# Cross attention in a fused decoder layer: the first attended values are read out ahead of two rotations

## What was changed

In every step but the first, ScalarE reads out the first attended values right behind the two roundings of the turned probabilities, ahead of the third part's rounding (`query(2)`), `middle(i, hf, 1)` and two weight pieces. VectorE does its share of the read-out ahead of `turn(3)`. TensorE's and GpSimd's programs stay as they are, and no instruction is added or removed.

```diff
@@ ScalarE, step2
                 if not first:
                     probs_hi(i - 1, 0)
                     probs_hi(i - 1, 1)
+                    out_hi2(i - 1, 0)
                 query(2)
                 middle(i, hf, 1)
                 next_piece(2)
                 next_piece(3)
-                if not first:
-                    out_hi2(i - 1, 0)
                 query(3)
                 middle(i, hf, 2)
                 query(4)
@@ VectorE, step2
                 if not first:
                     probs_lo(i - 1, 0)
                     probs_lo(i - 1, 1)
+                lo(0)
                 turn(3)
-                lo(0)
                 turn(4)
                 add(0)
                 lo(1)
```

## What the kernel has to compute

```python
x = x + self_attention(layernorm(x))
q = rope(layernorm(x) @ Wq); k = rope(ctx @ Wk); v = ctx @ Wv
attn = softmax(where(mask == 0, -1e9, q @ k.T / sqrt(128)))
x = x + (attn @ v) @ Wo
x = x + int8_ffn(layernorm(x))
```

## The kernel as it stood

| | before |
|---|---|
| median of 3 runs | 849.99 us (846.93 to 852.79) |
| profiled execution: own time, span | 851.11 us, 849.3 us |
| TensorE matmul busy | 738.1 us, 87% |
| VectorE busy | 614.1 us, 72% |
| ScalarE busy | 363.2 us, 43% |
| GpSimd busy | 526.7 us, 62% |
| mean granted TensorE clock | 0.942 |
| chain that ended last | PE 57%, DVE 21%, POOL 9%, issue 8%, ACT 4% |

### Profiler output for the unedited kernel

The page is one execution under the profiler, slowest core; times in us unless marked ns, Lnnn a source line. Parts: engine busy times, 40 slices in busy tenths (PEclk is TensorE's granted clock), DMA queues, the critical chain, the costliest instruction groups (busy, mean ns, idle before and its releaser), DMA issues.

```text
span 849.3 us, 14080 instructions
## 1 busy us (share of the span) xinstructions
PE 738.1 (87%) x5022; PEld 593.3 (70%) x5024; DVE 614.1 (72%) x984; ACT 363.2 (43%) x950; POOL 526.7 (62%) x470
## 2 busy tenths in 40 slices
PE   5769897679589998999999899989989998999683
PEld 5658796567468786877778687777868786787461
DVE  6786879885575866667586667758666775868887
ACT  4577787543342334244233514433342433334322
POOL 3863656756594759458565945866593676557235
PEclk9889999899799999999999999999999999999786
DMA  8000000013122010201201020120102010000002
GB/s 304 2 0 2 2 1 20 25 57 112 54 84 75 1 50 0 74 0 49 74 0 49 0 74 0 49 74 0 49 0 74 0 49 12 0 24 3 1 5 95
DMA packets 9518, 32.80 MB, mean 39 GB/s; under 512 B 1296, under 2 KB 1424, under 8 KB 7056
## 3 DMA queue, kind: packets, MB, share of 16 engines
q1 hardware_dynamic: 9104, 31.37, 10.4%
q0 software_dynamic: 384, 1.05, 0.4%
HBM read 30.32 MB, written 2.10 MB: 38 GB/s over the span
## 4 chain that ended last, share of the span: by engine, by line
PE 57%; DVE 21%; POOL 9%; issue 8%; ACT 4%; DMA 1%; SPq 0%; DVEq 0%; POOLq 0%; ACTq 0%
PE bank L338 15%; PE bank L340 14%; PE bank L339 14%; PE bank L536 5%; POOL rot_sb L1073 4%; DVE o2l_sb L1307 2%; DVE vdl_sb L1297 2%; PE both L565 2%; PE bank L455 2%; DVE pT1l_sb L1363 1%; POOL rest_sb L958 1%; DVE rope_s_sb L1283 1%; DVE rope_s_sb L1282 1%; POOL k2l_sb L958 1%; DVE rot_sb L1290 1%
## 5 line engine op out<-in xcount | busy, mean ns | idle before, releaser
L338 PE MATMUL bank<-woh_sb,o2h_sb 128*128 128x512 f32 x256 | 111.0, 434 | 33.6 <-DVE o2l_sb L1307 33.6
L338 PE MATMUL bank<-xTh_sb,wqh_sb 128*128 128x512 f32 (+1 forms) x320 | 122.5, 383 | 1.3 <-DVE xn_sb L1283 0.7
L340 PE MATMUL bank<-xTh_sb,wql_sb 128*128 128x512 f32 (+1 forms) x320 | 119.3, 373 | 0.0
L339 PE MATMUL bank<-xTl_sb,wqh_sb 128*128 128x512 f32 (+1 forms) x320 | 119.2, 372 | 0.0
L340 PE MATMUL bank<-woh_sb,o2l_sb 128*128 128x512 f32 x256 | 106.8, 417 | 0.0
L339 PE MATMUL bank<-wol_sb,o2h_sb 128*128 128x512 f32 x256 | 105.8, 413 | 0.0
L1313 DVE TENSOR_TENSOR x_sb<-x_sb,bank 128x512 f32<-128x512 f32 x64 | 44.0, 687 | 70.0 <-PE bank L340 69.7
L1096 POOL TENSOR_TENSOR s_sb<-s_sb,rs_sb 128x512 f32<-128x512 f32 x30 | 30.7, 1046 | 99.9 <-DVE rs_sb L1419 99.9
L338 PEld LDWEIGHTS bank<-woh_sb,o2h_sb 128*128 128x128 f32 x256 | 50.6, 198 | 53.6 <-issue 27.3
L674 ACT ACTIVATE q2h_sb<-rot_sb 128x512 bf16<-128x512 f32 x64 | 40.3, 629 | 108.2 <-DVE rot_sb L1290 58.3
L1278 DVE TENSOR_TENSOR rot_sb<-bank,cos_sb 128x512 f32<-128x512 f32 x80 | 55.1, 689 | 38.6 <-PE bank L340 22.9
(11 more groups left out here) (222 smaller groups left out, 2375.5 us busy)
## 6 DMA issues: line engine op xcount, KB each, us to landing
wq_raw_sb<-wq SPq DMA_DIRECT2D x9, 1024.0 KB, 7.1
wo_raw_sb<-wo SPq DMA_DIRECT2D x8, 1024.0 KB, 4.8
wv_raw_sb<-wv SPq DMA_DIRECT2D x9, 256.0 KB, 2.7
wk_raw_sb<-wk SPq DMA_DIRECT2D x9, 256.0 KB, 3.0
x_sb<-x SPq DMA_DIRECT2D x8, 256.0 KB, 7.0
wq_raw_sb<-ctxT SPq DMA_DIRECT2D x2, 1024.0 KB, 4.9
out<-x_sb SPq DMA_DIRECT2D x8, 256.0 KB, 2.0
s_sb<-mask SPq DMA_DIRECT2D x4, 128.0 KB, 5.1
```

The source lines that it names most:

```text
L338: nc.tensor.matmul(o, lhs[0], rhs[0], start=first, stop=False)
L339: nc.tensor.matmul(o, lhs[0], rhs[1], start=False, stop=False)
L340: return nc.tensor.matmul(o, lhs[1], rhs[0], start=False, stop=last)
```

## Timing with the edit

Change in run time: +0.47%.

The changed kernel takes 854.00 us (median of 10 runs, 853.33 to 857.16) against 850.49 us (median of 10 runs, 846.93 to 852.79) for the kernel before, measured beside it: ratio 1.0047, 95% interval 1.0031 to 1.0064. It is slower by about half a per cent, or 3.5 us. The profiled execution took 854.07 us with a span of 852.2 us.

What follows compares the result with a forecast made beforehand. The prediction took TensorE to bound the cross-attention steps; likeliest was a cost of 1.7 us a pair of steps, over 7.5 pairs 13 us more, giving 862 us, range 845 to 878.

Steps and rivals of the forecast that it cites:

- The side: Whole kernel: forecast slower, 862 us; chances: slower by over 1% 0.58, within 1% 0.29, faster by over 1% 0.13.
- The first wait goes: TensorE ahead of the output projection: waits of 2.93 us (splitting step) and 1.31 us (other kind) both removed.
- A new wait of 3.4 us in the splitting step and 2.7 us in the other stands ahead of the third tile: TensorE idles before the third tile, some 3.4 or 2.7 us, until the second attended values are read out.
- The other steps lose 1.3 us each, 3.0 where the clock falls: Steps without weight splitting: fourth rotation ends about 1.3 us later, third tile starts at about 450.1 instead of 448.82.
- The splitting step comes out 0.4 us longer: Weight-splitting step: third tile 1.3 us earlier, but 1.7 us come again if the new idle lowers the clock: +0.4.
- an earlier third tile: Splitting step: TensorE starts the third tile at 411.5 instead of 412.79, 1.3 us won.
- the end of the fourth rotation: VectorE in the splitting step: the fourth rotation still ends at about 408.0 (before: 407.93).
- the strongest way to the other side: Clock never lowered, VectorE's additions less stretched: third tile 2 us earlier in splitting steps, no later in others; 835 us.
- The forecast's sum of 1.7 us for a pair of steps: Likeliest cost of a splitting and another step together, clock lowered in the first and part of the others; 7.5 pairs.

## Review

### Why the prediction missed, and what the change did

The forecast was 862 us, 12 us more than before; 854.0 us was measured, 3.5 us more than the 850.5 of the kernel before. The side was right, the size more than three times too large.

The main cause of the measured outcome: TensorE's wait ahead of the first output tile was exchanged for one nearly as long ahead of the third. The second attended values stood in PSUM early, but ScalarE's read-out of them came behind two roundings that wait for the fourth rotation, and had become the last thing that the third tile waited for. One edit shows it: with the changed kernel's second read-out moved ahead of these two roundings, and the fourth rotation ending where it did, the wait fell from 2.72 to 0.72 us (from 2.35 to 0.34 in the other steps) and one execution took 816.0 us.

With ScalarE's half of the change alone (its early read-out, VectorE in its old order) the kernel took 841.3 us, with VectorE's half alone (its low half ahead of the third rotation, ScalarE as before), in one execution, 880.7; VectorE's half on top of ScalarE's costs the 12.7 us between 841.3 and 854.0. It lets the third tile start only 0.2 us (splitting steps) and 0.55 us (others) later, and takes away the first wait of 1.56 and 0.39 us. But TensorE's idle then comes in one piece, and with it the clock fell in five steps, where ScalarE's half alone had it fall in none. Of the 14.3 us by which the profiled steps 1 to 15 of the two kernels differ, 9.4 lie in these five.

The sum over a stretch that holds the steps 2 to 15, from TensorE alone, first before and then after (length, PE busy, granted clock, DMA share, GB/s):

```profile
271.00:794.30 523.30, 495.16 (x3551) 0.98 0.08 29
```

```profile
271.00:797.50 526.50, 490.72 (x3532) 0.99 0.08 29
```

Length less busy is 28.1 us of idle before and 35.8 us after: 7.6 us more idle. Busy time fell by 4.4 us, as fewer stretches ran at the lower clock. The difference is 3.2 us. Cut exactly at the steps, these fourteen grew by 3.8 us (522.6 to 526.3), and the whole of the two profiled executions by 3.0 (851.1 to 854.1).

Point by point:

- *The first wait goes.* Right: 2.93 and 1.31 us before, none after; the low half was ready ahead of TensorE's need in both kinds of step.
- *A new wait of 3.4 us in the splitting step and 2.7 us in the other stands ahead of the third tile.* Right in place and in what ends it, too long by 0.7 and 0.35 us: 2.72 and 2.35 us.
- *The other steps lose 1.3 us each, 3.0 where the clock falls.* Nearly right on the whole: six of the eight lost 0.95 to 0.98 us, the last 1.32, and one, after 2.38 us of idle, 2.52 with a lowered clock. Their sum of 9.7 us is near 8 x 1.3 = 10.4. The way to it was in part luck: the 1.3 us were to be the later end of the fourth rotation, and this ended only 0.5 us later (23.9 us into the step instead of 23.45). The rest came mostly from the second rounding behind it, which waited 0.40 us for a subtraction of GpSimd and before had waited for nothing.
- *The splitting step comes out 0.4 us longer.* This is the step that failed. It became shorter in all seven: by 1.61 to 1.64 us in three of them, by 0.31 to 0.39 in three, by 0.11 in the first. That is -6.0 us in place of 7 x 0.4 = +2.8. These 8.8 us are the miss of 8 us against 862, but for small differences in the other steps and in rounding.

The forecast had taken 1.3 us off for an earlier third tile and added 1.7 for the clock. Both terms were mis-sized. The smaller is the start of the third tile, and in it the end of the fourth rotation, forecast where it was before. Timelines of the changed kernel, VectorE, then ScalarE, then GpSimd:

```profile
401.00 1.22 DVE L1306 TENSOR_TENSOR o2l_sb<-both,o2h_sb 128x1024 fp32r<-128x1024 f32 x1 [2.03 <-ACT o2h_sb L674]
...
404.30 1.06 DVE L1289 TENSOR_TENSOR rot_sb<-rot_sb,rope_s_sb 128x512 f32<-128x512 f32 x1
...
407.56 0.77 DVE L1289 TENSOR_TENSOR rot_sb<-rot_sb,rest_sb 128x512 f32<-128x512 f32 x1
...
410.97 1.22 DVE L1306 TENSOR_TENSOR o2l_sb<-both,o2h_sb 128x1024 fp32r<-128x1024 f32 x1 [1.93 <-ACT o2h_sb L674]
```

```profile
408.36 0.63 ACT L674 ACTIVATE q2h_sb<-rot_sb 128x512 bf16<-128x512 f32 x1 [1.82 <-DVE rot_sb L1289]
409.40 0.63 ACT L674 ACTIVATE q2m_sb<-rope_s_sb 128x512 bf16<-128x512 f32 x1 [0.40 <-POOL rope_s_sb L957]
409.94 1.01 ACT L674 ACTIVATE o2h_sb<-both 128x1024 fp32r<-128x1024 f32 x1
```

```profile
407.74 1.63 POOL L957 TENSOR_TENSOR rope_s_sb<-rot_sb,q2h_sb 128x512 f32<-128x512 f32 x1
```

These rows lie 1.31 us later in their trace than the like ones of before (the step began at 384.16 instead of 382.85). Counted in the times of before, the fourth rotation ended at 408.33 - 1.31 = 407.0 instead of the forecast 408.0. Its last addition, two inputs in SBUF, took 0.77 us where it took 1.50 before, and the one of the third rotation 1.06; the forecast's 7.1 us from the end of the low half to the end of the fourth rotation leave 2.8 us for the two. The same addition varies with what GpSimd does at the time: here GpSimd's subtraction, begun 0.18 us after VectorE's addition, is the one stretched, 1.63 us where such a one takes 1.16. That took back 0.4 of the 1.0 us, as ScalarE's rounding (409.40) waited for it. The Trainium skill, "SBUF — State Buffer", section "Who interferes with whom", says that a VectorE instruction with two SBUF inputs contends with a GpSimd instruction that reads SBUF; the durations in this trace agree with that, 0.77 against 1.50 us for VectorE and 1.63 against 1.16 for GpSimd. The third tile so began at 412.33 - 1.31 = 411.0, 1.8 us earlier than before instead of the 1.3 forecast. Over seven steps that is some 3 us.

The larger term is the clock. The forecast let it fall after the new wait in every splitting step, at 1.7 us each. It fell in four of the seven, and costs 1.25 to 1.33 us (38.61 to 38.69 against 37.36 us, after waits of 2.72 to 2.77 us). Three steps without it and four at the lower price make some 7 us; behind the third tile 0.1 us a step was lost again. The 1.7 us were too much for the kernel before as well: from the start of the first tile to that of the third it took 8.28 us with the clock lowered and 6.81 without, 1.5 more.

The kernel before had the clock fallen in all seven splitting steps. That is where their gain comes from: with only the second read-out moved up and the first left late, one splitting step kept its clock and took 37.5 us, against the 37.36 us of the changed kernel's steps that kept theirs. By that one step, the exchange of one wait for the other is worth 0.1 us in a splitting step at like clocks, while it costs 1.0 us in each of the other steps. What the forecast named as the strongest way to the other side, no lowered clock and less stretched additions, came true by half: enough to make the splitting steps shorter, not enough to outweigh the others. The forecast's sum of 1.7 us for a pair of steps, 0.4 and 1.3, also holds no lowered clock in the other steps, though it speaks of one in part of them; it fell there in one of eight.

Open is what decides whether the clock falls after a wait of 2.4 to 2.9 us. With the whole change applied in the splitting steps only, waits of 2.74 to 2.76 us lowered it in five of the six steps from 3 to 13. With VectorE's half alone, the wait of 2.90 us at the first tile, after which the kernel before always had its clock fall, left it up in all splitting steps from 5 to 13. So neither the place nor the length of the wait decides it alone; no run isolated it.

### What to carry to other kernels

In an in-order queue a read-out moved ahead also moves everything it overtakes to the back, and what follows that: look for the next consumer of the same engine's later results before counting a removed wait as won. Where two engines share a hand-over, try each engine's half by itself; here one half was worth -1.0%, both together +0.5%, and the better fix was to move the second read-out as well (-4%), into a time in which its engine would have waited anyway. Count an engine's wait by its sum over all steps and not at the place where it stood. Compare steps at like granted clocks before a gain is put down to the order of instructions: where a splitting step gained 1.6 us here, 1.5 of it was the clock.

### What the runs showed of the hardware that was not expected

- Waits of TensorE of equal length end with either clock: in one execution a tile began at 0.50 after 2.72 us of idle and another at 1.00 after 2.77 us, in like places of like steps; once the clock was at 0.50 (299.20 to 302.50 us) after 2.38 us. The Trainium skill, "TensorE: Matmul & The Clock Gate", section "What's actually happening", says of the point at which the clock rises at a kernel's start that it depends on when the first matmul falls. The waits here concern its fall; that equal ones fared differently is in line with such a dependence, but no run here isolates it.
- The cost of a lowered clock in the cross attention was 1.25 to 1.5 us a step (38.61 against 37.36 us in the changed kernel, 39.0 against 37.5 with the first read-out late), on top of waits of 2.7 to 2.9 us. Two waits of 1.56 and 0.72 us in a step did not bring it about in any of the six splitting steps from 3 to 13.
- Of two colliding element-wise instructions of VectorE and GpSimd either can be the one that is stretched: VectorE's addition in the kernel before (1.50 us), GpSimd's subtraction in the changed one (1.63 us). In these rows it is the one that began second: VectorE's 1.50 us began 0.20 us behind a subtraction of GpSimd (at 406.43 and 406.23), GpSimd's 1.63 us began 0.18 us behind VectorE's addition.
